# Inverting 32x32 triangular systems: one substitution, or two halves joined by small products

## The diff under test

Each 32x32 system is split in blocks of 16. The two diagonal blocks are inverted by one set of 15 steps that works on both. Their turned inverses are written out twice, as `tt_blocks` and `t_blocks`. TensorE multiplies, for each system, the lower left block of the system by the inverse of the upper block (`cut_products`); ScalarE copies the product out with its sign turned; TensorE multiplies by the lower block's inverse (`lower_left`), and VectorE joins this with the lower diagonal block in `tt`. Each set is 128 matmuls of 32 rows by 16 columns. The lower right part's entries that the step needs are masked with `max` and a column of zeros and ones in `beta_decays`, whose two products become four. GpSimd forms the high sums of the turns ahead of the low sums, with a signal for each. The clearing of the inverse covers one bank in place of two.

```diff
 def solve(u, hh, first, meanwhile={}):
-    ln(dve.transpose(a_prob, at.rearrange("p c q i -> p i (c q)")))
-    dve.wait_ge(sem("inverse_cleared"), 2 * u + 2)
-    ln(dve.transpose(t_diagonal..., col...))
-    for j in range(C - 1):
+    ln(dve.transpose(a_prob, at.rearrange("p c q (b i) -> p b i (c q)", b=2)))
+    dve.wait_ge(sem("inverse_cleared"), u + 1)
+    ln(dve.transpose(t_diagonal..., col...))
+    for j in range(HC - 1):
         for do in meanwhile.get(j, ()):
             do()
-        rows, cols = C - 1 - j, j + 1
-        pr = prod[:, 0:rows * cols].rearrange("p (i c) -> p i c", c=cols)
-        ... one block of rows x cols
+        rows, cols = HC - 1 - j, j + 1
+        pr = prod[:, 0:rows * 2 * cols].rearrange("p (i b c) -> p i b c", b=2, c=cols)
+        ... two blocks of rows x cols
         ln(dve.tensor_tensor(pr, a, t, ALU.mult))
         ln(dve.tensor_tensor(below, below, pr, ALU.subtract))
-    vec(dve.transpose(tt[:].rearrange("p c q i -> p i (c q)"), t_prob), "tt_ready", u + 1)
+    t_rows = t_prob.rearrange("p i b j -> p i (b j)")
+    ln(dve.transpose(tt_blocks.rearrange("p c q i -> p i (c q)"), t_rows))
+    vec(dve.transpose(t_blocks.rearrange("p c q j -> p j (c q)"), t_prob.rearrange("p i b j -> p j b i")), "t_turned", u + 1)
+
+def finish_inverse(v):
+    dve.wait_ge(sem("low_full"), v + 1)
+    vec(dve.scalar_tensor_tensor(tt[:, :, :, HC:C], tt_blocks, lower, bank_low..., ALU.mult, ALU.add), "tt_ready", v + 1)
...
+def cut_products(u):                      # TensorE, at the end of the half
+    pe.wait_ge(sem("t_turned"), u + 1)
+    for c in range(NC):
+        for q in range(HQ):
+            x = (c * HQ + q) * HC
+            for s in MODES:
+                top = slice(s.start, s.start + HC)
+                mm = pe.matmul(bank_cut[s, x:x + HC], at[top, c, q, :], t_blocks[top, c, q, :], start=True, stop=True)
+    mm.then_inc(sem("cut_full"), 1)
+
+def lower_left(u):                        # TensorE, in the next half
+    pe.wait_ge(sem("cut_ready"), u + 1)
+    ... the same loops:
+                mm = pe.matmul(bank_low[s, x:x + HC], cut[s, c, q, :], tt_blocks[s, c, q, :], start=True, stop=True)
+    mm.then_inc(sem("low_full"), 1)
+
+def take_cut(u):                          # ScalarE
+    act.wait_ge(sem("t_turned"), u + 1)
+    act.activation(tt[:, :, :, 0:HC], tt_blocks, ACT.Copy, scale=upper).then_inc(sem("upper_ready"), 1)
+    act.wait_ge(sem("cut_full"), u + 1)
+    act.activation(cut[:, :, :, 0:HC], bank_cut..., ACT.Copy, scale=minus_lower).then_inc(sem("cut_ready"), 1)
...
 # TensorE, next half
 memory_read(v, vh, 0)
+lower_left(v)
 corrections(v, vh, 0)
...
 # VectorE, next half
 memories(right_sides, 0)
 turns_mod_1(u)
+if not first:
+    if hh == 0:
+        weigh_decays(n)
+    finish_inverse(v)
 memories(decayed_corrections, 0)
 add_low_turns(u)
...
 # VectorE, around solve: other work moved
-    meanwhile.update({8: [clip_decays], 16: [sum_decays], 24: [weigh_decays]})
+    meanwhile[9] = [clip_decays]
-    meanwhile[12] = [choose]
+    meanwhile[8] = [choose]
 solve(u, hh, first, meanwhile)
+if hh == 1 and not last:
+    sum_decays(n2)
...
 # beta_decays, for each of two banks
-free(dve.tensor_tensor(bd..., b, dec..., ALU.mult))
+ln(dve.tensor_tensor(bd_rows[:, :, 0:HC], bv[:, :, 0:HC], dec_rows[:, :, 0:HC], ALU.mult))
+free(dve.scalar_tensor_tensor(bd_rows[:, :, HC:C], bv[:, :, HC:C], upper, dec_rows[:, :, HC:C], ALU.max, ALU.mult))
...
 # GpSimd, end of the half
-low_turns(*after(n, hh))
-squares(u + 1)
 high_turns(*after(n, hh))
+squares(u + 1)
+low_turns(*after(n, hh))
```

More of the change, by code:

```diff
@@ L28 @@
 C = 32
+HC = C // 2
 NT = T // P
@@ L115, in shape_constants @@
                           np.tile(np.arange(E, dtype=f), (P, 1)), np.tile(np.arange(E, dtype=f) * CAP, (P, 1)),
-                          (E * CAP + k[:, None] + T * np.arange(TOPK)[None, :]).astype(f)], 1)
+                          (E * CAP + k[:, None] + T * np.arange(TOPK)[None, :]).astype(f),
+                          (j < HC).astype(f)[:, None], (j >= HC).astype(f)[:, None], -(j >= HC).astype(f)[:, None]], 1)
     return np.ascontiguousarray(mat), exps.reshape(1, -1), turns.reshape(1, -1)
@@ L190, in build @@
         o_id = o
+        o += 2 * E + TOPK
+        upper, lower, minus_lower = (cmat[:, o + i:o + i + 1] for i in range(3))
         ones = sbo("ones", [P, P])
@@ L268, in build @@
         pw = sb("pw", [P, NC, HQ, C])
-        prod = sb("prod", [P, HH * P])
+        prod = sb("prod", [P, 2 * P])
+        cut = sb("cut", [P, NC, HQ, C])
         state = sb("state", [P, Q, 2, DK])
@@ L276, in build @@
         at = cos_t[:].rearrange("p q t -> p (q t)").rearrange("p (c q i) -> p c q i", c=NC, q=HQ)
-        a_prob = bd[:].rearrange("p q c i -> p (q c) i")
+        bd_flat = bd[:].rearrange("p q c i -> p (q c i)")
+        a_prob = bd_flat.rearrange("p (i b j) -> p b i j", b=2, j=C)
+        a_blocks = bd_flat.rearrange("p (i x j) -> p i x j", x=4, j=HC)[:, :, 0:4:3, :]
+        tt_blocks = bd_flat[:, 0:HC * C].rearrange("p (c q i) -> p c q i", c=NC, q=HQ)
+        t_blocks = bd_flat[:, HC * C:2 * HC * C].rearrange("p (c q j) -> p c q j", c=NC, q=HQ)
         t_flat = last_two[:].rearrange("p b x -> p (b x)")
-        t_prob = t_flat.rearrange("p (i j) -> p i j", i=C)
-        t_diagonal = t_flat[:, 0:C * C:C + 1]
+        t_prob = t_flat[:, 0:HC * C].rearrange("p (i b j) -> p i b j", b=2, j=HC)
+        t_diagonal = t_flat[:, 0:HC * (C + 1)].rearrange("p (i x) -> p i x", x=C + 1)[:, :, 0:C].rearrange("p i (b j) -> p b i j", b=2)[:, :, :, 0]
+        bank_cut, bank_low = banks[7], banks[6]
         sq = rhs[:].rearrange("p q v -> p (q v)").rearrange("p (h t) -> p h t", h=HH)
@@ L295, in build @@
         DVE_TURNS = (13, 28)
-        V_STEPS = (95, 220)
-        G_STEPS = (29, 34)
+        V_STEPS = (66, 162)
+        G_STEPS = (27, 32)
         def after(n, hh):
@@ L622, in rank_choices @@
                 to_dve(ranks)
+            MODES = tuple(slice(32 * m, 32 * m + 32) for m in range(4))
+            def cut_products(u):
+                pe.wait_ge(sem("t_turned"), u + 1)
+                pe.sem_inc(sem("pe_held"), 1)
+                for c in range(NC):
[7 more added lines that the diff above has]
+                pe.wait_ge(sem("cut_ready"), u + 1)
+                pe.sem_inc(sem("pe_held"), 1)
+                for c in range(NC):
+                    for q in range(HQ):
+                        x = (c * HQ + q) * HC
+                        for s in MODES:
+                            mm = pe.matmul(bank_low[s, x:x + HC], cut[s, c, q, :], tt_blocks[s, c, q, :], start=True, stop=True)
+                mm.then_inc(sem("low_full"), 1)
             def front(n, hh):
@@ L676, in half @@
                     rank_choices(n - 1)
+                cut_products(u)
             front(0, 0)
@@ L690, in _ @@
                 memory_read(2 * NT - 1, 1, c)
+                if c == 0:
+                    lower_left(2 * NT - 1)
                 corrections(2 * NT - 1, 1, c)
@@ L791, in clear_inverse @@
                 if not first:
-                    act.wait_ge(sem("state_ready1"), since("state_ready1", 4 * v + 4))
-                for b in range(2):
-                    act.activation(last_two[:, b], zero[:].broadcast_to([P, 512]), ACT.Copy).then_inc(sem("inverse_cleared"), 1)
+                    act.wait_ge(sem("state_ready0"), since("state_ready0", 4 * v + 4))
+                act.activation(last_two[:, 0], zero[:].broadcast_to([P, 512]), ACT.Copy).then_inc(sem("inverse_cleared"), 1)
+            def take_cut(u):
+                act.wait_ge(sem("t_turned"), u + 1)
+                act.activation(tt[:, :, :, 0:HC], tt_blocks, ACT.Copy, scale=upper).then_inc(sem("upper_ready"), 1)
+                act.wait_ge(sem("cut_full"), u + 1)
+                act.activation(cut[:, :, :, 0:HC], bank_cut[:, :].rearrange("p (c q j) -> p c q j", c=NC, q=HQ), ACT.Copy, scale=minus_lower
+                               ).then_inc(sem("cut_ready"), 1)
             def half(n, hh, first=False, last=False):
@@ L863, in half @@
                 expand_kte(u, 0)
+                take_cut(u)
                 act.wait_ge(sem("tt_ready"), u + 1)
@@ L1104, in turns_mod_1 @@
             def turns_mod_1(u):
-                dve.wait_ge(sem("turns_summed"), u + 1)
+                dve.wait_ge(sem("high_summed"), u + 1)
                 ln(dve.tensor_scalar(cos_t[:], tm[3], ROUND0, -ROUND0, ALU.add, ALU.add))
@@ L1110, in add_low_turns @@
             def add_low_turns(u):
+                dve.wait_ge(sem("low_summed"), u + 1)
                 ln(dve.tensor_tensor(tm[3], tm[3], low, ALU.add))
@@ L1168, in beta_decays @@
                     s4 = slice(4 * b4, 4 * b4 + 4)
-                    free(dve.tensor_tensor(bd[:, s4].rearrange("p q c i -> p (q c i)"), b[:, :],
-                                           dec[:, s4].rearrange("p q c i -> p (q c i)"), ALU.mult))
+                    bv = b[:].rearrange("p (x i) -> p x i", i=C)
```

(48 more changed lines are left out.)

## What the kernel has to compute

```python
def step(S, inp):
    q_t, k_t, v_t, b_g, b_beta = inp
    S = S * jnp.exp(b_g)[..., None, None]
    kv = jnp.einsum('mbhk,mbhkv->mbhv', k_t, S)
    dv = (v_t[None] - kv) * b_beta[..., None]
    S = S + k_t[..., :, None] * dv[..., None, :]
    o_t = jnp.einsum('mbhk,mbhkv->mbhv', q_t, S)
    return (S, o_t)
...
(S, o) over t; angles of keys and queries: pos * exp(omega_log_scale) * inv_freq
```

## The kernel as it stood

| quantity | value |
|---|---|
| time, median of 3 | 7800.08 us (7797.38 to 7800.09) |
| profiled execution: time, span | 7801.93 us, 7800.2 us |
| PE busy | 4588.7 us, 59% |
| DVE (VectorE) busy | 6096.5 us, 78% |
| ACT (ScalarE) busy | 3290.5 us, 42% |
| POOL (GpSimd) busy | 3286.9 us, 42% |

### Profiler output for the unedited kernel

How to read it: one execution, slowest core, us unless ns; L and a number is a source line. 1 busy time by engine, 2 the same in 40 slices (tenths; PEclk the granted TensorE clock), 3 DMA queues, 4 the chain that set the end, 5 groups by cost and what they waited for, 6 DMA issues and landing times. The chain is left out here.

```text
span 7800.2 us, 198484 instructions
## 1 busy us (share of the span) xinstructions
PE 4588.7 (59%) x78633; PEld 3930.4 (50%) x78633; DVE 6096.5 (78%) x11133; ACT 3290.5 (42%) x5527; POOL 3286.9 (42%) x2021
## 2 busy tenths in 40 slices
PE   1565556655565555655556555665556555664994
PEld 0455445545455455554455454554555544554662
DVE  5788888888888888888888888888888888886003
ACT  0444444444444444444444444444444444443220
POOL 0544444444444444444443444444444444442003
PEclk6777778777777777877778777877777777887997
DMA  2000000000000000000000000000000000000223
GB/s 76 1 6 5 5 5 4 5 3 5 5 5 5 5 5 4 5 3 5 5 5 5 5 5 4 5 3 5 5 5 5 5 5 5 4 5 30 75 67 97
DMA packets 60165, 99.98 MB, mean 13 GB/s; under 512 B 11297, under 2 KB 48737, under 8 KB 58081
## 3 DMA queue, kind: packets, MB, share of 16 engines
q1 hardware_dynamic: 50784, 61.66, 2.4%
q0 software_dynamic: 8448, 25.18, 1.1%
HBM read 53.25 MB, written 33.55 MB: 11 GB/s over the span
## 5 line engine op out<-in xcount | busy, mean ns | idle before, releaser
L563 PE MATMUL bank<-rhs,te 128*64 128x64 f32 x8192 | 444.6, 267 | 1145.4 <-DVE rhs L1228 795.8
L1483 POOL TENSOR_TENSOR state<-state,gc_end 128x512 f32<-128x512 f32 x512 | 594.0, 1171 | 1122.4 <-PE bank L569 1066.3
L563 PEld LDWEIGHTS bank<-rhs,te 128*64 128x64 f32 x8192 | 371.6, 175 | 1231.1 <-DVE rhs L1228 1183.2
L546 PE MATMUL bank<-state,ke 128*64 128x64 f32 x16384 | 658.9, 248 | 349.9 <-DVE outT L1246 228.4
L546 PEld LDWEIGHTS bank<-state,ke 128*64 128x64 f32 x16384 | 617.4, 161 | 426.6 <-DVE state L1244 243.8
L737 ACT ACTIVATE te<-tt 32x256 f32<-32x256 f32 x1024 | 421.9, 412 | 896.2 <-DVE tt L1212 885.6
L1209 DVE TENSOR_TENSOR last_two<-last_two,prod 128x31 f32<-128x31 f32 (+15 forms) x1984 | 692.5, 349 | 68.1
L582 PE MATMUL last_two<-dvs,kte 128*64 128x64 f32 x16384 | 639.7, 236 | 172.2 <-DVE dvs L1235 172.2
L1207 DVE TENSOR_TENSOR prod<-bd,last_two 128x31 f32<-128x31 f32 (+15 forms) x1984 | 671.0, 338 | 71.7
L779 ACT ACTIVATE ke<-kq 32x512 f32<-32x512 f32 x1024 | 642.8, 628 | 198.3 <-DVE kq L1161 184.6
L582 PEld LDWEIGHTS last_two<-dvs,kte 128*64 128x64 f32 x16384 | 577.0, 150 | 188.2 <-DVE dvs L1235 179.2
(11 more groups left out here) (241 smaller groups left out, 11452.1 us busy)
## 6 DMA issues: line engine op xcount, KB each, us to landing
w_sb<-in_L_ffn_W_dram SPq DMA_DIRECT2D x16, 1024.0 KB, 9.3
expert_rows<-ke SPq DMA_DIRECT2D x1, 8192.0 KB, 21.0
xrows<-expert_rows SPq DMA_DIRECT2D x16, 512.0 KB, 8.3
expert_outputs<-yrow POOLq DMA_DIRECT2D x16, 512.0 KB, 3.4
xt<-_attn_hidden_states_dram SPq DMA_DIRECT2D x32, 128.0 KB, 2.1
xr<-_attn_hidden_states_dram SPq DMA_DIRECT2D x32, 128.0 KB, 2.0
x_after_attention<-xr SPq DMA_DIRECT2D x32, 128.0 KB, 1.7
xo<-x_after_attention SPq DMA_DIRECT2D x32, 128.0 KB, 3.7
```

The source lines that it names most:

```text
L546: mm = pe.matmul(bank_mem[g][s, q % 4 * DK:q % 4 * DK + DK], ke[:, c, r, q, s], state[:, hh * HQ + q, r, :], start=(r == 0), stop=(r == 1))
L563: pe.matmul(bank_mem[g][s, q % 4 * DK:q % 4 * DK + DK], te[:, q, s], rhs[:, q, :], start=True, stop=True)
L1483: pool.tensor_tensor(sv, sv, gc_end[:, vh, 4 * g:4 * g + 4, c].unsqueeze(2).broadcast_to([P, 4, 2 * DK]), ALU.mult).then_inc(sem(f"state_f ...
```

## On the chip

The edit hardly moved the run time (-0.45%).

The changed kernel takes 7762.77 us (median of 5 runs, 7759.64 to 7767.08), the kernel before 7797.38 us in the same comparison. The ratio is 0.9955, with a 95% interval from 0.9941 to 0.9970: faster by 35 us or 0.45%, where 397 us were forecast (7,400 against 7797.38). The time lies outside the range of the prediction.

The account below looks back on a forecast made before the run. The vector engine, busy 78% of the span, was taken to bound the main loop. Per half, 13.4 us less work against some 7 us new idle nets about 6.4 us, 410 us over 64 halves: 7,400 us, between 7,220 and 7,660.

Parts of the forecast that it names:

- the work saved: In VectorE's substitution steps: 14.7 us less per half, some 1.3 us given back, so 13.4 us of vector work.
- The rule of 0.16 us and 1 ns per element: Cost of a VectorE substitution operation: about 1 ns per element over a fixed 0.16 us.
- the earlier high turn sum: GpSimd's high sum of the turns, moved earlier: only keeps the second wait short; the low sum still has time.
- the chain of 16 us: From turned inverse to scaled corrections: products, copy, read, joining, expansion and corrections take about 16 us, about 9 us filled.
- the size of a set: TensorE's 128 small products per set: 5.5 us for the first set, 4.2 us for the second.
- what stands between the sets: Between TensorE's two product sets: a copy and the memory read, with no separate size given.
- Expansion and corrections: End of the chain: expansion takes 1.69 us; before the change corrections come back about 4 us after the inverse.
- New idle time: VectorE waiting on the new chain: some 7 us per half remain after other work fills about 9 us.
- the net: Vector work saved less new idle time: about 6.4 us per half, 410 us over 64 halves.

## Afterwards

### Why the prediction was wrong

**The main cause.** The change took 817 us of work from VectorE and gave it 777.9 us of new idle time. It put 32,768 more matmul records on TensorE, each with a weight load, between the turned inverse and the corrections, where VectorE has little else to do. Two things make the idle time: 410 us of it went when the products were taken out, and 367.5 us stayed without them.

The first is TensorE's supply of instructions. Taking out both sets of products and the copy between them made the changed kernel 393 us faster (7762.8 to 7369.5 us, one run). Keeping a quarter of the instructions, all on one place of the array, where a set without stops still takes 3.6 us at the lower clock, gave 344 us of that (7418.7 us, one run). And moving TensorE's loop jump, with every product kept, gave 215 us (7548.1 us).

The second is the order of the work. Without any product VectorE still had 367.5 us more idle time than before the change: right sides, turns and joining now stand ahead of expansion and corrections, which they covered before, and they stand behind the memory read and VectorE's own loop jump.

**What was right: the work saved.** The forecast was 13.4 us less vector work a half; 817.0 us over 64 halves are 12.8 us. The rule of 0.16 us and 1 ns per element held: the longest product of the new steps, 128 elements, takes 0.29 us.

**What was right: the earlier high turn sum.** VectorE shows no new wait for GpSimd's sums; its only repeated wait for GpSimd is at the states, 65.4 us in both kernels.

**The step that failed: the chain of 16 us.** The prediction let the scaled corrections come 16 us after the turned inverse. They came after 27.6 us at the end with the jump and after 19.7 us at the other, 23.7 us in the mean. Of its 16 us the prediction gave 9.7 to the two sets of products, and they took 11.6; it left 6.3 us for copy, memory read, joining, expansion and corrections, and all that is not a set took 12.1. So three quarters of the miss lie outside the sets.

**Its first term: the size of a set, near by luck.** The prediction took 5.5 us for the first 128 products and 4.2 us for the second, from rows of 63 and 33 ns. At 33 ns 128 products are 4.2 us; 5.5 us is 43 ns each, between the rows, and 63 ns would have given 8.1. Three errors stood in it, and they partly cancel. The rows are of records of 64 columns, the 63 ns of weight loads, and a float32 product is two records, so that these rates would have given 16 and 8 us. Products that go round four places of the array run nearly four times as fast as on one, 15 against 56 ns a record. And the stops for instructions put about as much back. The sets took 7.5 and 6.0 us at one end and 5.0 and 4.6 us at the other, 23.1 us a tile where the sum had 19.4, and that is 45 ns a product. It lies in the band of 33 to 63 ns, though neither the rate nor the stops were seen.

**Its second term, the larger miss: what stands between the sets.** The prediction's row for the memory read has 2.10 us, and it has no term for a loop jump. From the end of the first set to the start of the second it took 9.3 us at the end with the jump (4.3 us of standing still after it, 1.1 us more inside the read, and the low clock) and 5.2 us at the other, where the column products (1.9 us) also run and the read took 3.5 us. The jump was in the kernel before as well: TensorE stood still there for 121.5 us in all at the memory read. But the read ran during the long substitution (3107.32, and the inverse was turned at 3121.54), and nobody waited. In the changed kernel the first set, which waits for the turned inverse, stands ahead of jump and read. Issuing the read ahead of the first set took the whole of its new wait away from the right sides and gave 251 us (7511.6 us).

The low clock shows in the windows of the changed kernel (start and end, us, busy time of PE, PEld, DVE, ACT, POOL, granted clock, DMA share, GB/s): the stretch from jump to second set, the same stretch at the other end, and a later memory read of 2.10 us at the higher of the two clock levels, 2.4 GHz, where the others stand at 1.2 GHz.

```profile
3104.70:3113.90 9.20, 3.94 (x64) 3.69 (x64) 0.85 (x2) 0.67 (x1) 1.27 (x2) 0.50 0.11 36
...
3213.10:3218.30 5.20, 5.20 (x73) 5.10 (x72) 0.85 (x2) 0.69 (x1) 1.47 (x5) 0.52 0.01 3
...
3233.80:3236.00 2.20, 2.16 (x65) 2.12 (x66) 2.01 (x3) 1.34 (x3) 0.00 (x0) 1.00 0.04 7
```

**A term that held.** Expansion and corrections together took 3.8 us, where the kernel before had about 4.

**The sum.** New idle time was forecast at 7 us a half and came to 12.2 (777.9 us over 64). So the net was 12.8 - 12.2 = 0.6 us a half in place of 6.4, some 39 us of span. Even without any product the new idle time was 5.7 us a half, most of the 7 that were forecast for everything. The moves of read and jump are not separate terms that add up: together they gave 7515.0 us, no more than the read alone.

**What remains in every variant.** The scaled corrections wait 385 to 390 us in every kernel measured after the change, with or without products, against 98 us before. The order of VectorE's work accounts for it: the joining stands behind the right sides and the turns that used to cover expansion and corrections. The prediction had this term, within its 16 us. Placing the joining elsewhere was not tried, so what another order would give is not shown.

### What to carry to other kernels

When work moves to an engine as many tiny instructions, price the instructions as well as the arithmetic: count records (two for each float32 product here) and see how long a run of them the trace shows before the engine stands still with "issue". Ask also what in the engine's order lies between the new work and its readers, above all a loop jump or an old transfer that used to be hidden behind the very work that is taken away. A move of such an item is worth testing by itself and with its neighbours, since the gains of 251 and 215 us here did not add.

### What the runs showed of the hardware

- TensorE's instructions came in blocks of 128 matmuls with their loads, by transfers of 16,384 bytes. In the sets a block came every 3.4 to 3.8 us, while such a block of 32x16 products streams in 1.9 us at a granted clock of 0.50. In the rows shown a transfer starts 1.0 to 1.2 us after TensorE began a block and takes 0.9 to 1.3 us, and the next block begins 1.3 to 1.4 us after its end.
- Waiting did not bring more blocks: with TensorE idle for 5.5 us ahead of a set, the first stop still came after 124 matmuls. Sets of a quarter of the instructions at 56 ns a matmul record showed no stop.
- A 32x16 product record takes 15 ns when four places of the array take turns and 56 ns on one place alone, both at a granted clock of 0.50; at 0.96 the latter was 35 ns (64 in 2.26 us). The Trainium skill, TensorE: Matmul & The Clock Gate, section Packing small matmuls, says that matmuls on different 32x32 tiles of the array overlap. By that rule the traces agree, with nearly the full factor of four for products of only 16 columns.
- A loop jump cost TensorE up to 4.3 us of standing still, and VectorE 3.3 us in the mean (98.0 us in 30 times in the kernel before). TensorE's stop, too, ended some 1.8 us after an instruction transfer ended.
